# Expert slots in tiles of 128, a last stage written out step by step, and weight rows fetched in neighbouring pairs

### What is the reference?

```python
# one layer: x -> x + s * silu(f), on xn = layernorm(x)
q, k, v = split(xn @ Wqkv)                       # 8 heads of 32
offsets = [0, 1, 2, 4, ..., 2048]                # 13 of them
tele = softmax(q . k[s - offsets] / sqrt(32)) @ v[s - offsets]
conv_h = causal_depthwise_conv(v, 7 taps)
fq, fk = elu(q) + 1, elu(k) + 1
low = fq @ (fk^T v) / (fq . sum(fk) + 1e-6)
s = xn + (tele + conv_h + low) @ Wo
weights, indices = top_k(softmax(xn @ Wg), 4)    # 32 experts, at most 2,048 pairs each
y[token] += swiglu(xn[token], W1[e], W2[e], W3[e]) * weight     # hidden width 128
f = y + swiglu(xn, Ws1, Ws2, Ws3)
```

### Which lines change?

Slots are handed out in tiles of 128 rows, 160 of them. A group is two neighbouring tiles, so 80 groups of 256 rows are computed instead of 96, and each of its two tiles has its own expert, hence its own W1, W3 and W2; the hidden products run on 128 columns each instead of 256. W1 and W3 are loaded with two neighbouring rows in one partition (1 KB in a piece instead of two of 512 B), and the token rows are turned from every second column to match. The last stage has no loops. GpSimd takes the indices of a gather straight from the table, without a copy; the normalised rows are added to the product with Wo by one more matmul with the identity, and no longer by VectorE; the minimum ahead of the exponential is made by ScalarE as a Relu of the negative.

```diff
--- before.py
+++ after.py
-NGR = T * TOPK // GT + NE
-SLOTS = NGR * GT
+NTL = T * TOPK // P + NE
+NGR = NTL // 2
+SLOTS = NTL * P
...
-                    clear_slots(sp, xs_dram, zero, cleared, 9 + g, 10 + g if g < NG - 1 else 9 + NG - 1)
+                    clear_slots(sp, xs_dram, zero, cleared, min(9 + g, CLEARS), min(10 + g, CLEARS))
...
-                ts(ng[:], ng[:], 1.0 / GT, (GT - 1.0) / GT - 0.5 + 0.5 / GT, ALU.mult, ALU.add)
+                ts(ng[:], ng[:], 1.0 / P, (P - 1.0) / P - 0.5 + 0.5 / P, ALU.mult, ALU.add)
...
-                tt(G1[:], c[:].unsqueeze(1).to_broadcast([P, NGR, NE]), ig[:].unsqueeze(2).to_broadcast([P, NGR, NE]),
+                tt(G1[:], c[:].unsqueeze(1).to_broadcast([P, NTL, NE]), ig[:].unsqueeze(2).to_broadcast([P, NTL, NE]),
                    ALU.is_le)
...
-        WA = [k.sb(f"j_wa{b}", [P, 2, KD, HM]) for b in range(2)]
-        WB = [k.sb(f"j_wb{r}", [P, D]) for r in range(RING)]
+        WA = [k.sb(f"j_wa{b}", [P, 2, 2, KD, HM]) for b in range(2)]
+        WB = [k.sb(f"j_wb{r}", [P, 2, D]) for r in range(RING)]
...
-                    e = sp.value_load(EXP[0:1, bass.ds(g, 1)], min_val=0, max_val=NE - 1)
+                    e = [sp.value_load(EXP[0:1, bass.ds(2 * g + t, 1)], min_val=0, max_val=NE - 1) for t in range(2)]
...
-                    for i, w in enumerate((w1, w3)):
-                        sp.dma_start(WA[b][:, i, :, :], w[bass.ds(e, 1)].rearrange("e (k p) n -> p (e k) n", p=P)
-                                     ).then_inc(wa_in[b], 16)
+                    for t in range(2):
+                        for i, w in enumerate((w1, w3)):
+                            sp.dma_start(WA[b][:, t, i, :, :], w[bass.ds(e[t], 1)].rearrange("e (p k) n -> p (e k) n", k=KD)
+                                         ).then_inc(wa_in[b], 16)
                     if first < 1:
 
                         sp.wait_ge(o_ready, g - RING + 1)
-                    sp.dma_start(WB[r][:], w2[bass.ds(e, 1)].rearrange("e p n -> p (e n)")).then_inc(wb_in[r], 16)
+                    for t in range(2):
+                        sp.dma_start(WB[r][:, t, :], w2[bass.ds(e[t], 1)].rearrange("e p n -> p (e n)")
+                                     ).then_inc(wb_in[r], 16)
...
-                            last = pe.transpose(tp[:, d, t * P:(t + 1) * P], xs[b][:, t, d * P:(d + 1) * P], ident[:])
+                            last = pe.transpose(tp[:, d, t * P:(t + 1) * P], xs[b][:, t, d:D:KD], ident[:])
...
-                    pe.wait_ge(wa_in[b], 32 * (g // 2) + 32)
+                    pe.wait_ge(wa_in[b], 64 * (g // 2) + 64)
...
                     for i in range(2):
-                        for d in range(KD):
-                            last = pe.matmul(hp[b][:, i, :], WA[b][:, i, d, :], xT[b][:, d, :],
-                                             start=(d == 0), stop=(d == KD - 1))
+                        for t in range(2):
+                            own = slice(t * P, (t + 1) * P)
+                            for d in range(KD):
+                                last = pe.matmul(hp[b][:, i, own], WA[b][:, t, i, d, :], xT[b][:, d, own],
+                                                 start=(d == 0), stop=(d == KD - 1))
                     last.then_inc(h_ready, 1)
...
-                        last = pe.matmul(op[:, t, :], gate[b][:, t * P:(t + 1) * P], WB[r][:], start=True, stop=True)
+                        last = pe.matmul(op[:, t, :], gate[b][:, t * P:(t + 1) * P], WB[r][:, t, :], start=True, stop=True)
...
 def stage_mix1: @block.gpsimd
-                def step(j, b, first):
-                    if not first:
-                        pool.wait_ge(got[b], 4 * TOPK * (j - b))
-                        pool.sem_inc(waited, 1)
-
+                for j in range(NJ):
+                    b = j % RING
+                    if j >= RING:
+
+                        pool.wait_ge(got[b], 16 * TOPK * (j // RING))
                         pool.wait_ge(f_ready, j - RING + 1)
-                        pool.sem_inc(waited, 1)
-                    pool.tensor_copy(ix[b][:], GIDX[:, bass.ds(j, 1), :].rearrange("p a n -> p (a n)")
-                                     ).then_inc(ix_ready, 1)
-                    pool.wait_ge(ix_ready, j + 1)
-                    pool.sem_inc(waited, 1)
                     for n in range(TOPK):
                         pool.indirect_dma_start(gt[b][:, n, :], None, o_dram,
-                                                bass.IndirectOffsetOnAxis(ix[b][:, n:n + 1], 0)).then_inc(got[b], 16)
-                by_rings(pool, NJ, step)
...
 def stage_mix1: @block.tensor (new body)
+                def convolved_and_rows(j):
+                    r, b = j % RING, j % 2
+                    pe.wait_ge(cT_in[r], 16 * (j // RING) + 16)
+                    if j >= 2:
+
+                        pe.wait_ge(res_ready, j - 1)
+                    for d in range(KD):
+                        pe.matmul(ap[b][:], cT[r][:, d, :], wo[:, d, :], start=(d == 0), stop=False)
+                    rows_of(pe, j)
+                    pe.matmul(ap[b][:], ident[:], xr[r][:], start=False, stop=False)
...
+                for j in range(NJ + 1):
+                    if j < NJ:
+                        turn_features(j)
+                    if j >= 1:
+                        convolved_and_rows(j - 1)
+                    if j < NJ:
+                        linear(j)
+                    if j >= 1:
+                        attended(j - 1)
...
 def stage_mix1: @block.scalar
-                def exp(j, b):
+                def exp(j):
+                    b = j % 2
+                    if j >= 2:
+
+                        act.wait_ge(fq_ready, j - 1)
+                    act.activation(by_head(ex[b]), heads(Q, j), ACT.Relu, scale=-1.0).then_inc(min_ready, 1)
                     act.wait_ge(min_ready, j + 1)
-                    act.activation(ex[b][:], ex[b][:], ACT.Exp).then_inc(ex_ready, 1)
-
-                def step(j, r, has):
-                    b = r % 2
-                    if has(0):
+                    act.activation(ex[b][:], ex[b][:], ACT.Exp, scale=-1.0).then_inc(ex_ready, 1)
...
 def stage_mix1: @block.vector
-                def low(j, b):
-                    ve.tensor_scalar(by_head(ex[b]), heads(Q, j), 0.0, None, ALU.min).then_inc(min_ready, 1)
...
-                        total = link(ve.tensor_tensor(s1[b][:], ap[b][:], xr[r2][:], ALU.add))
...
-                        part = link(ve.scalar_tensor_tensor(th[b][:], th[b][:], 0.5, s1[b][:], ALU.mult, ALU.mult))
+                    part = link(ve.scalar_tensor_tensor(th[b][:], th[b][:], 0.5, ap[b][:], ALU.mult, ALU.mult))
...
+                for j in range(NJ + 2):
+                    if j < NJ:
+                        features(j)
+                    if 1 <= j <= NJ:
+                        attention_and_experts(j - 1)
+                    if j >= 2:
+                        gated(j - 2)
```

More of the change, by code:

```diff
@@ L44 @@
 SENT_EARLY = 27
+CLEARS = SLOTS // 1024
 class Chain:
@@ L650, in _ @@
                         store_taps(g - 1)
-                    clear_slots(sp, xs_dram, zero, cleared, 9 + g, 10 + g if g < NG - 1 else 9 + NG - 1)
+                    clear_slots(sp, xs_dram, zero, cleared, min(9 + g, CLEARS), min(10 + g, CLEARS))
                 store_taps(NG - 1)
                 sp.wait_ge(padded, 16)
-                sp.wait_ge(cleared, 16 * (NG - 1))
+                sp.wait_ge(cleared, 16 * (CLEARS - 9))
                 for b in two:
@@ L1014, in stage_projections_and_routing @@
         E, A, B, OH, SL, PR = (K[:, n, :, :] for n in range(6))
-        G1 = K[:, 5:8, :, :].rearrange("p h j e -> p (h j) e")
+        G1 = K[:, 3:8, :, :].rearrange("p h j e -> p (h j) e")
         M8, IF = K[:, 6, :, 0:8], K[:, 7, :, 0:8]
@@ L1018, in stage_projections_and_routing @@
         mx, POS, KEPT = k.sb("h_mx", [P, NJ]), k.sb("h_pos", [P, NJ, TOPK]), k.sb("h_kept", [P, NJ, TOPK])
-        ie, ig = k.sb("h_ie", [P, NE]), k.sb("h_ig", [P, NGR])
+        ie, ig = k.sb("h_ie", [P, NE]), k.sb("h_ig", [P, NTL])
         tri, ones = k.sb("h_tri", [P, P]), k.sb("h_ones", [P, P])
-        ng, sa, sb_, ex = k.sb("h_ng", [P, NE]), k.sb("h_sa", [P, NE]), k.sb("h_sb", [P, NE]), low[0][:, 0:NGR]
+        ng, sa, sb_, ex = k.sb("h_ng", [P, NE]), k.sb("h_sa", [P, NE]), k.sb("h_sb", [P, NE]), low[0][:, 0:NTL]
         bank = [k.ps(f"g_bank{n}", [P, 2 * D]) for n in range(8)]
@@ L1084, in _ @@
                                allow_small_or_imprecise_dtypes=True))
-                link(pool.iota(ig[:], pattern=[[1, NGR]], base=0, channel_multiplier=0,
+                link(pool.iota(ig[:], pattern=[[1, NTL]], base=0, channel_multiplier=0,
                                allow_small_or_imprecise_dtypes=True))
@@ L1337, in _ @@
                 tt(d[:], c[:], ng[:], ALU.subtract)
-                ts(d[:], d[:], float(GT), None, ALU.mult)
+                ts(d[:], d[:], float(P), None, ALU.mult)
```

(164 more changed lines are left out.)

1 line of the change is left out of this document (added).

### What did one profiled run look like?

One profiled execution on the slowest core, in us unless ns is written; L12 is line 12 of the kernel. 1 busy time (PEld: TensorE's weight loads), 2 busy tenths in 40 slices (PEclk: granted clock), 3 DMA queues, 4 the chain that ended last, 5 costly groups with the idle time before them and its releaser, 6 DMA issues. The chain is left out here.

```text
span 1570.0 us, 23042 instructions
## 1 busy us (share of the span) xinstructions
PE 1095.8 (70%) x6992; PEld 807.8 (51%) x6992; DVE 1177.0 (75%) x2160; ACT 492.6 (31%) x991; POOL 611.9 (39%) x512
## 2 busy tenths in 40 slices
PE   4516554455307978987578988898978898556665
PEld 3415554344203867876146656665656565344444
DVE  6588997944683788887788786777776877477777
ACT  2426665110045432322013232333232333122221
POOL 0010000009700247775661706070706070877775
PEclk9857888567658998999799999999999999888887
DMA  9015555998233004444235554555554555266664
GB/s 345 21 57 216 213 193 173 289 330 306 83 107 121 1 15 151 170 167 149 90 104 165 163 165 141 164 175 167 151 164 141 164 172 173 91 191 196 200 194 143
DMA packets 254749, 251.98 MB, mean 160 GB/s; under 512 B 19520, under 2 KB 239040, under 8 KB 252608
## 3 DMA queue, kind: packets, MB, share of 16 engines
q1 hardware_dynamic: 207008, 182.87, 37.1%
q10 hardware_dynamic: 35360, 34.35, 7.2%
q0 software_dynamic: 12288, 33.57, 6.8%
HBM read 145.60 MB, written 105.12 MB: 160 GB/s over the span
## 5 line engine op out<-in xcount | busy, mean ns | idle before, releaser
L1716 POOL TENSOR_TENSOR j_acc<-j_acc,j_pr 128x1024 f32<-128x1024 f32 x80 | 189.3, 2366 | 20.8 <-DVEq L1788 9.9
L1582 PE MATMUL j_hp<-j_xT,j_wa 128*128 128x256 f32 x768 | 183.8, 383 | 0.0
L1582 PEld LDWEIGHTS j_hp<-j_xT,j_wa 128*128 128x128 f32 x768 | 147.7, 193 | 27.8 <-issue 8.1
L1889 POOL DMA_INDIRECT m_gt<-slots_out,m_ix x128 | 127.5, 996 | 56.3 <-issue 31.0
L1716 POOL TENSOR_TENSOR j_acc<-j_pr 128x1024 f32<-128x1024 f32 x8 | 18.8, 2352 | 329.1 <-DVEq L1788 329.1
L1104 POOL DMA_INDIRECT slots_in<-g_xr,SIDX x108 | 120.8, 1119 | 38.3 <-issue 32.0
L1607 PE MATMUL j_slot<-K,j_sh 128*128 128x512 f32 x224 | 117.0, 641 | 21.4 <-DVE j_prod L1749 12.0
L1757 DVE TENSOR_REDUCE j_sc<-j_prod 128x32 f32<-128x1024 f32 x104 | 127.7, 1228 | 3.6
L1607 PE MATMUL j_slot<-V,j_sh 128*128 128x512 f32 x224 | 114.1, 624 | 21.2 <-DVE j_pr L1780 16.0
L1656 ACT COPY j_ob<-j_op 128x512 f32<-128x512 f32 x96 | 56.3, 586 | 216.5 <-PE j_op L1594 216.4
L590 PE MATMUL c_vtp<-ident,c_v 128*128 128x128 f32 x256 | 44.6, 347 | 105.1 <-DVE c_v L517 105.1
(11 more groups left out here) (305 smaller groups left out, 2469.5 us busy)
## 6 DMA issues: line engine op xcount, KB each, us to landing
slots_in<-zero SPq DMA_DIRECT2D x24, 1024.0 KB, 5.3
j_xs<-slots_in SPq DMA_DIRECT2D x96, 256.0 KB, 3.2
j_wa<-in_L_ffn_W_dram SPq DMA_DIRECT2D x192, 128.0 KB, 2.7
slots_out<-j_ob ACTq DMA_DIRECT2D x96, 256.0 KB, 2.6
v_powers<-c_v SPq DMA_DIRECT2D x16, 1024.0 KB, 4.0
e_table<-padded_taps SPq DMA_DIRECT2D x32, 512.0 KB, 7.3
e_table<-v_powers SPq DMA_DIRECT2D x32, 512.0 KB, 6.1
j_wb<-in_L_ffn_W_dram SPq DMA_DIRECT2D x96, 128.0 KB, 3.0
```

The source lines that it names most:

```text
L1582: last = pe.matmul(hp[b][:, i, :], WA[b][:, i, d, :], xT[b][:, d, :], start=(d == 0), stop=(d == KD - 1))
L1716: pool.tensor_tensor(dst, first[:], PR[n % NPR][:], ALU.add).then_inc(folded, 1)
L1889: pool.indirect_dma_start(gt[b][:, n, :], None, o_dram, bass.IndirectOffsetOnAxis(ix[b][:, n:n + 1], 0)).then_inc(got[b], 16)
```

### What were the times without the change?

| | |
|---|---|
| median of three runs | 1579.62 us |
| the profiled execution, its span | 1571.74 us, 1570.0 us |
| granted TensorE clock, mean | 0.868 |
| TensorE matmuls busy | 1095.8 us (70%) |
| VectorE busy | 1177.0 us (75%) |
| GpSimd busy | 611.9 us (39%) |
| W1 and W3 loads | 192 of 128 KB, 2.7 us to landing |
| W2 loads | 96 of 128 KB, 3.0 us to landing |
| VectorE reduction of 1,024 elements to 32, L1757 | 1228 ns |
| attention and expert stage, matmuls | from about 840 to 1355 us |
| last stage | from 1366.0 to 1570 us |

### Faster or slower?

The edit saved 4.6% of the run time.

The changed kernel took 1505.65 us, the median of four runs between 1501.68 and 1508.39, beside 1578.32 us for the kernel before on the same chip: 0.954 of its time, with a 95% interval of 0.951 to 0.958. The profiled execution spans 1499.6 us against 1570.0.

A forecast was written before the change was run, and what follows sets the result against it. TensorE was taken as nearly full in the expert stage and GpSimd as pacing the last stage. Sum: 1579.6 - 20 (expert stage) - 18 (last stage) + 4 (routing) = 1545.6 us; predicted 1545 us, between 1518 and 1568.

The forecast's parts named there:

- the term of the expert stage: Expert stage: TensorE falls from 309 us for 96 groups to 287 us for 80, saving 22 us, 20 counted on the path.
- The saved groups: Expert stage: 80 groups instead of 96, each group before priced at 3.22 us of TensorE.
- The split products: Expert stage: a group's hidden products as 16 matmuls of 128 columns at 0.131 us, 2.10 us instead of 1.73.
- Each group still has about 6 us to fetch its own: Expert stage: weight loads grow from 288 to 480, yet each group has about 6 us to fetch its weights.
- The last stage: 18 us.: Last stage, paced by GpSimd: 30 us less without the copies, 18 us counted because TensorE may become the limit.
- the 30 us that the missing copies promised: Last stage: gathers at about 1.0 us plus 0.3 us issue, 166 us in all instead of 196.
- The routing: 4 us more.: Routing: compare and reduction over 2,048 more elements add about 4 us for both on the path.
- The forecast danger: Expert stage: 128-column matmuls each take the load's 0.198 us, 64 us more, kernel about 1630 us; slower given 0.05.

The follow-up runs named there:

- run 80: The kernel before with 80 groups of one expert instead of 96, pairs whose row would lie behind the 80th group left out: 1510.47 us, 0.960 of before.

### Why was the prediction wrong?

The direction and two of three terms were right; the term of the expert stage was mis-sized, and it carries the miss.

The main cause of the measured 73 us is the smaller number of groups. The kernel before, made to run 80 groups instead of 96 (it leaves out the token-expert pairs whose row would lie behind the 80th group) and otherwise unchanged, took 1510.5 us beside 1573.1, 62.6 us less; its expert stage was 64.3 us shorter. Of that stage's gain, 47.0 us is TensorE's busy time and 17.3 us its idle time. The last stage changed alone won 20 us more. Against that, the expert stage of the changed kernel is 7.9 us longer than that of the 80 groups with one expert each, and the routing grew by 4.3 us; together that makes about 70 of the 73 us.

**"TensorE saves 22 us, and I count 20 us on the path."** This is the step that failed: between the traces the stage shrank by 56.4 us. The term is 16 saved groups at 3.22 us, 51.5 us, less 80 groups whose split products cost 0.37 us more each, 29.6 us. Its parts came out unlike:

- **The saved groups** were priced about right: 47.0 us of busy time instead of 51.5, by the run with 80 groups of one expert.
- **The split products** were priced far too high. From the 80 groups of one expert to the changed kernel TensorE's busy time in the stage grew by 6.2 us (473.1 to 479.3) and not by 29.6, the slower turning from every second column included. The forecast compared two measures: 1.73 us before, from start to start in one stretch, and 16 x 0.131 us after, busy time by count in another stage. By one measure in this stage, busy time by count, a matmul of 256 columns took 183.8/768 = 0.239 us before and one of 128 columns 156.7/1280 = 0.122 us after, so two narrow ones cost about one wide one.
- **The waits** were not in the sum at all, and TensorE's idle time in the stage fell by 15.6 us. One of them stood in a row that the prediction used: 1.24 us ahead of a turning, until ScalarE had copied the rows turned before. In the kernel before there were 25.3 us of such waits, in the changed one 0.8 us. The schedule puts the turning of a group a fixed 6 steps ahead of its gate. Worked out from that schedule, with 96 groups 14 of them turn in the very step of the hidden product of the group three places earlier; the copy that the turning needs waits for that product, and TensorE stands still. With 80 groups the schedule has no such case. That waits ahead of the turning cost time is shown by the kernel before with 5 steps instead of 6 and 96 groups: 1546.7 us beside 1573.1, with the stage's idle TensorE time down by 23.0 us; ahead of the turning the waits for that copy fell by 15.4 us and those for token rows by 9.1. Gains of that edit and of the fewer groups are not to be added, since the fewer groups remove the same waits.

So the 36.4 us that the forecast of 20 us missed are 23.4 us for the split, 15.6 us for the waits and 1.9 us that it held back from its own 21.9, less 4.5 us on the saved groups.

**"Each group still has about 6 us to fetch its own" weights.** That held, barely, and it is not free. With two experts to a group, SyncE's queue needs about 5 us for a round of loads, and its waits for a free weight buffer fall from 170.1 to 11.7 us over 440 us of the stage. The expert stage takes 570.5 us with the tiles of 128 alone (weights, turning and last stage as before) and 559.4 us in the changed kernel, against 551.5 us with 80 groups of one expert. TensorE's waits for token rows ahead of the turning, 18.0 and 13.4 us in the first two, do not show in the third (9.9 us in the kernel before, with 96 groups); where 96 groups were run with two experts each they were 44.9 us and the kernel took 1607 us. That the queue is the next limit is read from these traces; the run with one expert took the second loads away only together with the split products, so the share of each is not shown.

**"The last stage: 18 us."** It was 19.1 us between the traces, and 1552.9 us beside 1572.6 with the last stage changed alone. The number is right, in part by luck, for the reason given was half right. GpSimd's gathers go on setting the pace, but the 30 us that the missing copies promised were not cut by TensorE, busy 135.9 of 183.8 us. They were cut by the gathers and the idle time ahead of them: 177.1 us instead of 166, most of it because a gather took 1060 ns on average and not about 1.0 us (996 ns before). The long ones coincide with one VectorE pass, the gating of the summed expert rows: 1298 ns for the 30 gathers during which it runs, 987 ns for the others. With the last stage changed alone the average was 1014 ns, so the new last stage by itself does not bring all of it. No run tried the cause.

**"The routing: 4 us more."** Its compare went from 3.36 to 5.49 us and its reduction from 3.35 to 5.49 us, 4.3 us together; the forecast's own figures, 2,048 more elements at 1.23 us for 1,024, twice, give 4.9. The stage behind began 5.1 us later, but in a run where the routing was unchanged it also began at 757.1 us instead of 751.3, so the start alone proves nothing.

**The forecast danger, weight loads that cannot hide behind 128-column matmuls,** did not come. The 1,280 loads were busy for 156.2 us beside 156.7 us of matmuls, with 0.9 us of idle time ahead of the matmuls; a matmul took 0.122 us and not the load's 0.198. The Trainium skill, in "TensorE: Matmul & The Clock Gate", section "Step-by-step: what each phase is for", says that the next tile's weights load while this tile's matmul runs; the trace agrees, with the 156.2 us of loads and 156.7 us of matmuls side by side.

**The paired weight rows and the turning from every second column** gave nothing by themselves: alone in the kernel before, 1579.6 us beside 1572.6. Beside the tiles they may help: the expert stage is 11.1 us shorter with them, and the parts measured one by one multiply to 0.973 x 0.989 x 1.004 = 0.966 where the whole change is 0.954. With two experts to a group there are twice as many such loads to a group in a queue with little slack left, and the median issue of a W1 or W3 load took 376 ns with the pairs and 414 ns without (342 and 382 ns in the kernel before with and without them). Each of these stage lengths is from one trace and no run put the pairs alone beside the tiles, so what this is worth stays open.

### What carries over to other kernels?

Price the work before and after by the same measure, both from start to start or both by busy time, and best from the same stage: a mixture made the split products 29.6 us dearer on paper where 6.2 us were measured. Add the idle time ahead of each part of a unit too: fewer units remove both, and here 80 groups instead of 96 were worth 62.6 us. A fixed schedule with fixed leads fits one density of work; when waits for the part just ahead of it show up in a row, moving the lead by one step may be worth more than an edit of the arithmetic (26 us here for one number). And when a group needs more loads, count the issuing queue's time for a round, not only bytes: with two experts it rose to 5 us of a 6 us interval.

### What had not been expected of the hardware

In the turning of token rows, loading a stationary operand of 128 float32 columns from every second column took 203 ns on average, against 141 ns from consecutive ones; the matmuls behind it were 8% busier (63.6 against 58.7 us). Consecutive columns alone do not make a load short: the hidden products' stationary operands, also 128 consecutive float32 columns, took 193 ns in the kernel before. Why those of the turning were shorter is not shown.

In the last stage, which no longer copies its indices, one indirect gather in each step took 1.4 to 1.5 us in the stretch shown and the next one 1.1 us, while the shortest of all took 946 ns, much as before (942 ns); in the kernel before the gathers between 1440 and 1453 us all took 0.94 to 1.03 us. All 20 gathers longer than 1.3 us have one VectorE pass of 0.42 us over 256 columns running beside them, and so have the only two of that length in the kernel before. The pass alone does not decide it: in the kernel before 30 gathers ran beside it too, at 1090 ns on average. Whether it holds them up was not tried.
